# Holding two register counts at zero or above at each load in a graph kernel

## The chip, the cores and the metric

The kernel runs on one core of one Trainium2 chip. The metric is the device time of one execution in microseconds, the median of the runs shown. A core has five engines with instruction streams of their own: PE (TensorE), DVE (VectorE), ACT (ScalarE), POOL (GpSimd) and SP (SyncE). Each has a sequencer that reads its instructions in order, does register work, branches and semaphore waits itself, and hands the rest to its datapath.

## The reference

A block of four graph layers on x of 6250 nodes and 128 features, with 106250 edges (src, dst) sorted by dst. Each layer normalises the rows of x, computes h, and adds what it gets to x:

```python
# L0: hyperbolic layer      support = segment_sum(xt[src], dst)
# L1: graph attention       alpha = softmax over the edges of each dst; out = segment_sum(xw[src]*alpha, dst)
#                           then 25 steps of integrate-and-fire on out, mean of the spikes
# L2: typed message passing aggA = segment_sum(x[src]*m_t, dst); aggB = segment_sum(x[dst]*m_t, src), t < 4
# L3: two graph convolutions, out = segment_sum(h[src]*norm, dst), each with a layer norm
```

What costs time is the gather of rows by src for each edge and the sum of them by dst, six times over all edges, and a seventh walk over the edges for the attention.

## The kernel before

The 6250 nodes are 49 blocks of 128 rows, kept in SBUF. The edges are 832 tiles of 128, and four tiles are a chunk, so there are 208 chunks. A walk over the edges takes one chunk after the other, in a loop of 52 passes with four chunks written out in each (`RING` = 4 buffers). The walks are, in order, l0, g1, gb, l2, l2b, l3a and l3b.

In a walk of the plain kind (l0, l2, l2b, l3a, l3b), POOL issues four gathers per chunk (line 550: 128 rows each, by the indices in `IDX`) into one of four buffers of `GATHERED`. ACT writes the indices of the chunk that will use the same buffer next (line 831). DVE makes a one-hot of each tile's destinations within a block of nodes (lines 1198 and 1204). PE multiplies one-hot and rows, four matmuls of fp32 per chunk (line 658). DVE adds the result to the block's rows (line 1220) and signals on its sequencer that the buffer is free (line 1242), for which POOL waits before it fills it again.

Since the edges are sorted, most chunks lie in one block of nodes; some reach into more. A table in SBUF (`RANGES`, or `RANGES_SRC` for l2b) holds four words for each chunk: how many further blocks it reaches into (`more`), how many further blocks came before it in the walk (`before`), and its first block. Every engine that needs them loads the four words into registers with `read` (line 302; the TENSOR_LOAD has line 303), and `block_values` (line 309) takes copies of three of them, of which only those that are used are emitted (line 306 in the trace). `others` (line 315) branches past the loop over further blocks where `more` is zero, and waits in and after that loop are against `before + w + 1` and the like.

PE loads the table in l0, gb, l2, l2b, l3a and l3b, DVE in all seven walks, and ACT in g1 and gb.

Walk g1 gathers attention rows, and PE (line 715), ACT (line 884) and DVE (line 1478) take the maximum of each destination's scores; DVE signals a free buffer at line 1505. Walk gb has no gather by POOL: SP brings back the rows that g1 kept. For each chunk DVE runs a chain of its own: `score` (load of the table for chunk c + 2, wait for PE's spread of the block's attention terms, line 723, reduction at line 1534, four small operations at lines 1555 to 1561), `weigh` (line 1565, after ACT's exponential, line 952), the one-hot of chunk c + 1 (line 1198) and the addition of chunk c (line 1220). Between gb and l2 lie the spiking steps (lines 1611 to 1624 on DVE), the dense products of layer 2, and POOL's writing of a second edge list.

Of the kernel before, what the change touches and what calls it, by code (L numbers as in the profile page):

```python
# [32 lines left out]
ALU = mybir.AluOpType  # L33
# [25 lines left out]
def program(nc, x, src, dst, etype, weight, w0, b0, w1, att_src, att_dst, b1,  # L59
# [55 lines left out]
    with ctx:  # L115
# [181 lines left out]
        def ranges(eng, sets=2):  # L297


            regs = [[eng.alloc_register(f"range_{eng.engine.name}_{p}_{k}") for k in range(REGS)] for p in range(sets)]  # L300

            def read(c, p=0, table=RANGES):
                eng.load(regs[p], table[0:1, bass.ds(c * REGS, REGS)])  # L303

            def values(p, names):
                return [eng.snap(r, min_val=0, max_val=b) for r, b in zip(regs[p], names)]  # L306

            def block_values(p):
                return values(p, (NB, NB * NCH, NB - 1))

            def blocks(c, table=RANGES):
                read(c, 0, table)
                return block_values(0)

            def others(p):

                return eng.If_ne(regs[p][0], 0)

            return read, blocks, block_values, others

# [280 lines left out]
        def _(pe):  # L601
# [32 lines left out]
            def dense(name, count, w):  # L634
# [3 lines left out]
                with pe.Fori(0, NG) as g:  # L638
# [10 lines left out]
                    last.then_inc(dn.mm, 1)  # L649

            read, blocks, block_values, others = ranges(pe, RING)

            def sums(rows, ready, k, p):
# [143 lines left out]
        def _(act):  # L797
# [72 lines left out]


            read, blocks, block_values, others = ranges(act)
            act.wait_ge(s_drow, 64)
            wk = walks["g1"]
# [160 lines left out]
        def _(dve):  # L1035
# [95 lines left out]
            dve.sem_inc(s_info, 1)  # L1131

            read, blocks, block_values, others = ranges(dve, RING)

            def split(source, scratch, parts):
# [576 lines left out]
```

## Time and profile before

| what | value |
|---|---|
| median of the runs shown | 9433.94 us |
| lowest and highest of 3 runs | 9428.69 and 9439.14 us |
| profiled execution, its span | 11044.3 us |
| profiled execution, any other time of its own | the profile gives none beside the span |
| mean granted TensorE clock in the profile | 0.568 of full speed |
| DVE, POOL, PE busy in the span | 36%, 53%, 36% |

The profiled execution is 1610 us longer than the median run. The page counts an engine as busy in datapath instructions only; register, branch, semaphore and DMA-issuing instructions are not in the shares. They can be read one line at a time, in the view of one source line, which lists them under the engine's name with a q (DVEq, PEldq, ACTq).

### The profile page before, as it was taken

What the parts mean: (1) busy time and instruction counts of PE and PEld (TensorE: products, weight loads), DVE (VectorE), ACT (ScalarE), POOL (GpSimd) and SP (SyncE); (2) the same over time, 40 slices, a digit from 0 to 9 for tenths busy, and PEclk for the clock granted to TensorE, in tenths of its full rate; (3) what the DMA queues carried; (4) which work ended last, traced back from release to release, by engine and by line L of the source; (5) the groups of instructions that cost most, each with busy time, mean ns of one, the idle gap of its engine ahead of it and who ended that gap; (6) DMA issues with size and microseconds to landing.
All of it is one profiled execution on the core that took longest, in us unless ns stands there. A gap on an engine that the chain in (4) does not pass through costs nothing. (4 is left out here: it accounts for less than half of the span.)

```text
span 11044.3 us, 116200 instructions
## 1 busy us (share of the span) xinstructions
PE 4003.0 (36%) x18072; PEld 3408.2 (31%) x18073; DVE 3958.5 (36%) x9685; ACT 1410.5 (13%) x3057; POOL 5820.6 (53%) x5941
## 2 busy tenths in 40 slices
PE   1333423333345554321033443333333333333332
PEld 1333323333335552010033333333323333233332
DVE  5335664444445557920011111111122222422224
ACT  1000011111124445710000000000000000000000
POOL 0667744555430003777766666666645565356664
PEclk6555556666665555555556665555555555555555
DMA  1111103333332221000011111111111111111111
GB/s 42 43 42 42 44 25 92 93 90 91 89 88 81 81 81 36 1 21 21 7 54 52 53 53 47 42 42 43 43 39 40 41 42 42 35 41 42 42 43 41
DMA packets 364720, 548.58 MB, mean 50 GB/s; under 512 B 124102, under 2 KB 217114, under 8 KB 364650
## 3 DMA queue, kind: packets, MB, share of 16 engines
q0 software_dynamic: 186368, 330.08, 11.1%
q1 hardware_dynamic: 148330, 190.56, 5.6%
q10 hardware_dynamic: 29952, 27.28, 1.0%
q14 instruction: 60, 0.49, 0.0%
q8 instruction: 10, 0.16, 0.0%
HBM read 448.36 MB, written 99.13 MB: 50 GB/s over the span
## 5 line engine op out<-in xcount | busy, mean ns | idle before, releaser
L658 PE MATMUL PS<-GATHERED,OH 128*128 128x128 f32 (+1 forms) x10240 | 2403.2, 416 | 4359.3 <-issue 1547.1
L658 PEld LDWEIGHTS PS<-GATHERED,OH 128*128 128x128 f32 x10240 | 2145.9, 312 | 4664.6 <-issue 2130.2
L550 POOL DMA_INDIRECT GATHERED<-row_tab,IDX x2496 | 2464.6, 987 | 1899.6 <-issue 1030.8
L550 POOL DMA_INDIRECT GATHERED<-gat_tab,IDX x832 | 784.8, 943 | 898.4 <-DVEq L1505 509.8
L575 POOL DMA_INDIRECT list_dram<-REC_NOW,PLACE_NOW x832 | 912.5, 1097 | 313.8 <-issue 258.4
L550 POOL DMA_INDIRECT GATHERED<-typed_b_tab,IDX x832 | 817.9, 983 | 483.1 <-issue 241.0
L550 POOL DMA_INDIRECT GATHERED<-typed_tab,IDX x832 | 808.9, 972 | 479.6 <-issue 234.8
L715 PE MATMUL PS<-IDENT,GATHERED 128*128 128x128 f32 x3328 | 588.1, 355 | 968.6 <-DVEq L1505 823.1
L1220 DVE TENSOR_TENSOR X<-X,PS 128x128 f32 x512 | 146.6, 286 | 2013.7 <-remote 1305.8
L715 PEld LDWEIGHTS PS<-IDENT,GATHERED 128*128 128x128 f32 x3328 | 544.3, 188 | 1012.4 <-issue 1010.5
L1204 DVE TENSOR_SCALAR OH<-IOTA,DSTF,WF 128x128 f32 x2048 | 601.1, 361 | 678.5 <-issue 648.1
L658 PE MATMUL PS<-T,OH 128*128 128x132 f32 x2048 | 541.6, 446 | 343.5 <-DVE OH L1198 292.0
L1220 DVE TENSOR_TENSOR T<-T,PS 128x128 f32 x512 | 145.7, 285 | 1237.2 <-remote 688.6
L658 PEld LDWEIGHTS PS<-T,OH 128*128 128x128 f32 x2048 | 466.0, 330 | 376.7 <-DVE OH L1198 336.4
L569 POOL COPY PLACE_NOW<-PLACE 128x16 int32 (+1 forms) x52 | 12.1, 232 | 1059.0 <-DVE ACC L1220 1059.0
L831 ACT ACTIVATE IDX<-SRCF 128x4 int32 x816 | 167.5, 205 | 2648.9 <-DMA GATHERED<-row_tab,IDX 2500.9
L1478 DVE CUSTOM_DVE_ANT_0 H<-PS,EQ 128x512 f32<-128x512 f32 x520 | 328.1, 687 | 404.8 <-remote 296.0
L1478 DVE CUSTOM_DVE_ANT_0 H<-PS,SCR 128x512 f32<-128x512 f32 x504 | 318.1, 687 | 402.9 <-remote 339.7
L1198 DVE TENSOR_TENSOR OH<-IOTA,DSTF 128x512 f32 (+1 forms) x512 | 352.5, 688 | 90.0 <-issue 86.2
L1220 DVE TENSOR_TENSOR ACC<-ACC,PS 128x129 f32 (+1 forms) x512 | 146.9, 287 | 662.9 <-PE PS L658 294.1
L754 PE MATMUL PS<-ACC,WSB 128*128 128x448 bf16 x350 | 157.8, 555 | 283.3 <-ACT ACC L975 282.0
L1198 DVE TENSOR_TENSOR OH<-IOTA,REC 128x512 f32 (+1 forms) x256 | 177.4, 693 | 172.9 <-issue 171.3
(243 smaller groups left out, 3912.5 us busy)
## 6 DMA issues: line engine op xcount, KB each, us to landing
gat_rows<-GATHERED SPq DMA_DIRECT2D x208, 264.0 KB
GATHERED<-gat_rows SPq DMA_DIRECT2D x208, 264.0 KB, 2.8
GATHERED<-row_tab,IDX POOLq DMA_INDIRECT x2496
ROWI<-dst_rows ACTq DMA_DIRECT2D x208, 128.0 KB
ROWI<-dst_rows SPq DMA_DIRECT2D x208, 128.0 KB
GATHERED<-gat_tab,IDX POOLq DMA_INDIRECT x832
list_dram<-REC_NOW,PLACE_NOW POOLq DMA_INDIRECT x832
GATHERED<-typed_tab,IDX POOLq DMA_INDIRECT x832
```

Source lines behind the costliest of these rows:

```text
L550: pool.indirect_dma_start(out=rows, out_offset=None, in_=table, in_offset=bass.IndirectOffsetOnAxis(ap=IDX[:, k:k + 1], axis=0),).then_inc ...
L569: pool.tensor_copy(PLACE_NOW[:, now:now + BATCH], PLACE[:, bass.ds((2 * i + k) * BATCH, BATCH)]).then_inc(batch_copied, 1)
L575: pool.indirect_dma_start(out=list_dram, out_offset=bass.IndirectOffsetOnAxis(ap=PLACE_NOW[:, now + t:now + t + 1], axis=0), in_=REC_NOW[: ...
L658: last = mm(bank(p)[:, 0:r.shape[1]], onehot(p, t), r, start=(t == 0), stop=(t == CT - 1))
L715: last = nc.tensor.transpose(bank(HEADS * (u % 2) + h)[:, t * P:(t + 1) * P], col.to_broadcast([P, P]), IDENT[:, :])
L754: last = mm(SPIKES[:, k, :], IDB, SPK[t % 2][:, k * (GB * D // 2):(k + 1) * (GB * D // 2)], start=(t == 0), stop=(t == LIF_T - 1))
L831: nc.scalar.activation(IDX[:, u * CT:(u + 1) * CT], column[:, bass.ds((RING * (i + 1) + u) * CT, CT)], ACT.Copy).then_inc(wk.idx, 1)
L1198: return v.tensor_tensor(onehot(p, 0, CT).rearrange("p (t w) -> p t w", t=CT), IOTA[:, bass.ds(b * P, P)].rearrange("p (o w) -> p o w", o= ...
L1204: last = v.tensor_scalar(onehot(p, t), IOTA[:, bass.ds(b * P, P)], DSTF[:, bass.ds(c * CT + t, 1)], weights[:, bass.ds(c * CT + t, 1)], AL ...
L1220: return v.tensor_tensor(dest, dest, bank(p)[:, 0:F], ALU.add)
L1478: last = v.tensor_tensor_reduce(out=unused[h], in0=bank(HEADS * (u % 2) + h), in1=(EQ if u % 2 == 0 else SCR)[:, :], scale=1.0, scalar=-BI ...
```

## The change

The function `ranges`, which every engine calls once, allocates two more registers per set. After each load of the four words, `read` now computes max(word, 0) of the first two, `more` and `before`, into them, and `values` and `others` use the results in place of the loaded words. The third word, the first block, is used as loaded. The words in the table are zero or above already.

```diff
             regs = [[eng.alloc_register(f"range_{eng.engine.name}_{p}_{k}") for k in range(REGS)] for p in range(sets)]
+            counts = [[eng.alloc_register(f"count_{eng.engine.name}_{p}_{k}") for k in range(2)] for p in range(sets)]
 
             def read(c, p=0, table=RANGES):
                 eng.load(regs[p], table[0:1, bass.ds(c * REGS, REGS)])
+                for k in range(2):
+                    eng.reg_alu(counts[p][k], regs[p][k], 0, ALU.max)
 
             def values(p, names):
-                return [eng.snap(r, min_val=0, max_val=b) for r, b in zip(regs[p], names)]
+                return [eng.snap(r, min_val=0, max_val=b) for r, b in zip(counts[p] + regs[p][2:], names)]
 
             def others(p):
 
-                return eng.If_ne(regs[p][0], 0)
+                return eng.If_ne(counts[p][0], 0)
```

## Rows read from the trace of the kernel before

**Rows 1.** The page: its head, and busy us of each engine with instructions.

```profile
span 11044.3 us, 116200 instructions
PE 4003.0 (36%) x18072; PEld 3408.2 (31%) x18073; DVE 3958.5 (36%) x9685; ACT 1410.5 (13%) x3057; POOL 5820.6 (53%) x5941
```

**Rows 2.** The page's costliest groups, POOL's gathers: busy us, mean ns | idle before, releaser.

```profile
L550 POOL DMA_INDIRECT GATHERED<-row_tab,IDX x2496 | 2464.6, 987 | 1899.6 <-issue 1030.8
L550 POOL DMA_INDIRECT GATHERED<-gat_tab,IDX x832 | 784.8, 943 | 898.4 <-DVEq L1505 509.8
...
L550 POOL DMA_INDIRECT GATHERED<-typed_b_tab,IDX x832 | 817.9, 983 | 483.1 <-issue 241.0
L550 POOL DMA_INDIRECT GATHERED<-typed_tab,IDX x832 | 808.9, 972 | 479.6 <-issue 234.8
```

**Rows 3.** Windows of the six gather walks, line 550 alone: their sum in us.

```profile
sum 8029.00, POOL 4863.32; mean POOL 810.55
```

**Rows 4.** Timeline in l3b: start, us, engine, line, operation, [idle before].

```profile
10013.47 0.95 POOL L550 DMA_INDIRECT GATHERED<-row_tab,IDX  x1 [0.30 <-issue]
```

**Rows 5.** Line 306 from 9108 to 9118 us: ns min/median/max, first and last start.

```profile
L306 DVEq FUSED_REGOPS  x2: 698/1046/1395, 9111.1 to 9116.7; - x2
```

**Rows 6.** Windows, walk gb: us, busy us of PE, PEld, DVE, ACT, POOL, clock, DMA.

```profile
3245.00:4283.00 1038.00, 583.31 (x3072) 521.13 (x3072) 561.73 (x1858) 415.27 (x721) 0.39 (x3) 0.50 0.29 81
```

**Rows 7.** Waits of DVE in walk gb: us in total, times, longest.

```profile
DVE ACC L1220 <- PE PS L658: 117.2, 51, 2.4
DVE AT_EDGE L1534 <- PE PS L723: 90.3, 50, 5.4
DVE AT_EDGE L1534 <- issue: 87.4, 157, 1.1
...
DVE T L1565 <- ACT T L952: 2.0, 1, 2.0
```

**Rows 8.** DVE's sequencer from 3808.0 to 3809.1 us, by line, columns as in rows 5.

```profile
L1242 DVEq EVENT_SEMAPHORE  x1: 21/21/21, 3808.0 to 3808.0; - x1
L303 DVEq FUSED_REGOPS  x1: 64/64/64, 3808.1 to 3808.1; - x1
L303 DVEq TENSOR_LOAD <-RANGES x1: 345/345/345, 3808.2 to 3808.2; - x1
L306 DVEq FUSED_REGOPS  x1: 47/47/47, 3808.6 to 3808.6; - x1
L54 DVEq ALU_OP  x2: 40/40/40, 3808.7 to 3809.0; - x2
L54 DVEq FUSED_REGOPS  x1: 53/53/53, 3808.8 to 3808.8; - x1
L56 DVEq EVENT_SEMAPHORE  x2: 21/21/21, 3808.8 to 3808.9; - x2
L1534 DVE TENSOR_REDUCE AT_EDGE<-PS x1: 259/259/259, 3809.0 to 3809.0; 128x32 f32<-128x96 f32 x1
```

**Rows 9.** Register instructions in walk gb at lines 306 and 54, columns as above.

```profile
L306 DVEq FUSED_REGOPS  x625: 47/93/111, 3246.2 to 4282.5; - x157
L306 PEldq FUSED_REGOPS  x415: 32/38/141, 3250.9 to 4278.5; - x139
...
L54 DVEq ALU_OP  x1068: 40/40/45, 3257.8 to 4264.9; - x178
```

**Rows 10.** Timeline of DVE in walk gb: the reduction inside a pass and after its turn.

```profile
3809.01 0.26 DVE L1534 TENSOR_REDUCE AT_EDGE<-PS 128x32 f32<-128x96 f32 x1 [0.45 <-issue]
...
3812.74 0.26 DVE L1534 TENSOR_REDUCE AT_EDGE<-PS 128x32 f32<-128x96 f32 x1 [0.67 <-issue]
```

**Rows 11.** The page's DMA queue of instructions, and the group that starts a spiking pass.

```profile
q14 instruction: 60, 0.49, 0.0%
L1611 DVE MEMSET ACC<- 128x896 f32 x7 | 5.6, 805 | 14.3 <-issue 13.3 <-DVEq L1598 1.0
```

## The prediction

> **What bounds the kernel now.** I read the profile in the order in which it narrows the question: span and busy shares, the costliest groups, the stretches, and then the register instructions themselves, because the change adds nothing else. The span is 11044.3 us and no engine is busy for more than 53% of it [rows 1]. The runs shown take 9433.9 us in the median, 1610 us less than the profiled span, so I first had to find out where the profile makes the kernel slower. Register instructions that elsewhere take 40 to 110 ns take 698 to 1395 ns in some short stretches of the trace, one after the other [rows 5, 9]. Those stretches lie in the gather walks. I take them for a cost of recording, since the runs without a profile have no room for them; that is read from the times and is not shown.
>
> What bounds the six gather walks (l0, g1, l2, l2b, l3a, l3b) without that cost? POOL issues 4992 gathers in them, 2496 + 832 + 832 + 832, with 2464.6 + 817.9 + 808.9 + 784.8 = 4876.2 us busy [rows 2], and 0.30 us pass between one gather and the next even where POOL waits for nobody [rows 4]. Its own pace is thus 4876.2 + 4992 x 0.30 = 6374 us. The six walks fill 8029 us of the profiled span [rows 3], so everything else fills 11044.3 - 8029.0 = 3015 us. If everything else costs the same in a plain run, the walks have 9433.9 - 3015 = 6419 us there. That is POOL's own pace plus 45 us, or 7.5 us for each walk's start and end. So in a plain run POOL sets the time of the six walks, and PE, DVE and ACT, which read the chunk table there, run beside it.
>
> The seventh walk, gb, is different. POOL does nothing in it (0.39 us busy), and it takes 1038 us for 208 chunks, 4.99 us each [rows 6]. DVE is busy for 561.7 us of it, and what it waits for [rows 7] is the next view. Ahead of the first reduction of a chunk (L1534) it waits 157 times for "issue", that is for its own sequencer, and 50 times for PE's spread matmuls (L723). ACT is hardly ever late for it (2.0 us, once). DVE is therefore a serial chain here: its sequencer in three chunks of four, PE in the rest. None of the stretches with slow register instructions lies in gb: there the copies after the load take 47 to 111 ns on DVE and 32 to 141 ns on PE at most [rows 9].
>
> **The change part by part.** Each load of a chunk's four words is followed by two register operations, max(word, 0) into two further registers, and the waits, loops and branches use those. Nothing is taken away and no queue is passed; what waits behind the new operations is the next instruction of the same sequencer. There are 208 loads per walk and engine, plus a few at the ends: PE in six walks, DVE in all seven, ACT in g1 and gb.
>
> In the gather walks the operations lie beside POOL. POOL takes 4 x (0.99 + 0.30) = 5.2 us per chunk [rows 2, 4], and two operations on each of two engines add less than 0.4 us to chains that have to end only before the ring of four buffers comes round. I cost them at nothing there, except at the ends of a walk, where a read on DVE and one on PE lie on the path: six times some 0.17 us, 1 us in all. If that cover were gone, they would cost what the third rival says.
>
> In gb the read is on the path. Between the signal that ends one chunk (L1242, 3808.0) and the reduction that starts the next (L1534, 3809.0) the sequencer runs eight instructions of 21 + 64 + 345 + 47 + 40 + 53 + 21 + 21 = 612 ns [rows 8], and DVE itself idles for the last 0.45 us, put down to "issue" [rows 10]. The eight steps took 0.9 to 1.1 us (starts are printed to 0.1 us), so 36 to 61 ns lie between two instructions; four of the eight gaps hold a wait or a signal, so I take 36 for two plain register instructions. One more instruction in that row delays the reduction by all of its time.
>
> What the two operations become is not in the trace. The kernel's neighbouring register operations appear as one FUSED_REGOPS: the two copies right after the load are one instruction of 47 ns [rows 8]. So I expect the two max to make one more such instruction, 47 + 36 = 83 ns. From below, they could join the copies' instruction: its forms run from 47 to 111 ns on DVE [rows 9], so joining costs 0 to 64 ns. From above, they stay two ALU_OPs of 40 ns [rows 9]: 2 x (40 + 36) = 152 ns. A gain has no row: no instruction and no wait goes. I take 83, the row nearest to it, the copies.
>
> In the 50 chunks where DVE waits for PE, the delay is PE's own read ahead of L723: 38 ns for the like instruction [rows 9] and a gap of 36 to 61, which is 74 to 99 ns; DVE's 83 is then hidden in the wait, and I count 83 again. ACT's two operations are covered by its slack in gb. The sum: 208 x 83 ns = 17.3 us in gb and 1 us at the ends of walks, 18.3 us. Made against the profiled span that is 11044.3 + 18 = 11063 us, too small a change to be read from a span with 1600 us of recording in it; against the median it is 9433.9 + 18.3 = 9452 us, +0.19%.
>
> The rows give an ALU_OP on DVE as 40 ns and at least 36 more to the next [rows 8, 9]. The Trainium skill, "Runtime: NRT & Kernel Launch", section on instruction fetch mechanics, speaks of an issue floor of about 20 cycles per instruction. At the 0.96 GHz that "Advanced Engine Details and Errata" (Clock Domains) gives for DVE's sequencer that is 21 ns as an estimate, and one added instruction per chunk would cost 4.4 us in gb, 9438 us. The trace has no plain register instruction with its gap near 21 ns.
>
> **The rivals.**
> First, the two operations stay apart. Then DVE's path in gb grows by 152 ns per chunk, 31.6 us, and the kernel takes 9434 + 33 = 9467 us, +0.35%: slower. It decides once a read costs over 86 ns, since 0.2% is 18.9 us and 1 us falls at the ends. For it: single ALU_OPs are common on DVE. Against it: adjacent copies are fused.
>
> Second, they join the copies. Then a read costs 0 to 64 ns, 0 to 13 us in all; I take 6, or 9440 us. For it: longer FUSED_REGOPS exist. Against it: a member that must wait for another's result, as the copies wait for the max here, may not be free.
>
> Third, the gather walks are not covered by POOL after all, and DVE's or PE's chain sets part of their time. Fully exposed, 6 x 208 x 83 ns = 104 us more, 9556 us. For it: POOL waited for DVE's L1242 or L1505 in the profile. Against it: the sum above leaves 45 us for everything that is not POOL's pace.
>
> Fourth, code placement. In the one loop with a visible pause at its start, the spiking stage, DVE idles 13.3 us for "issue" ahead of six of its seven groups, 2.2 us each [rows 11]. If the longer program gave gb's loop that pause, 51 passes x 2.2 = 112 us would come on top, 9564 us; if it took the pause from the spiking stage, 13 us would go, which with the 18 leaves 9439 us. In gb the turn of the loop shows no such pause: 0.67 us of idle ahead of L1534 against 0.45 us inside it [rows 10], and the whole run moved only 0.49 MB over the larger instruction queue [rows 11]. This is the rule of the skill's page "Runtime: NRT & Kernel Launch" (instruction fetch mechanics) that a taken branch to a page outside the fetched window stalls; the trace agrees in that only the longest loop pauses.
>
> That the change does not do what it says, because the counts are never negative, touches only the values, not the instructions.
>
> **How the numbers follow.** A measurement of this kernel tells about 0.2% from no change, 18.9 us. One fused instruction: 0.50, 9452 us, from 9446 to 9459 with the bounds of gap and of PE's step; it falls on either side of 0.2%, somewhat more often below. Joined with the copies: 0.25, 9434 to 9447. Apart: 0.12, 9464 to 9472. Walks exposed: 0.06. Loop pause in gb: 0.04. Some gain that no row shows: 0.03. Slower by over 0.2%: 0.44 (0.22 of the first case, and the apart, exposed and pause cases). Within 0.2%: 0.53. Faster: 0.03. The range, 9434 to 9470, leaves out the exposed, the pause and the gain cases and tails of the others, 0.19 together.
>
> **What would show it.** In the changed trace: one more FUSED_REGOPS per load on DVE, PE and ACT near L303 (or longer ones, or ALU_OPs); gb about 17 us longer than 1038, with more idle ahead of L1534 for "issue" and the same busy time; POOL's gathers and their 0.30 us unchanged. A gb that grows by less than 10 or more than 25 us puts the price wrong; a median that moves by more than gb does puts the cover of POOL wrong.

## The result, and the profile after

The changed kernel takes 9444.25 us in the median of 20 runs (9431.44 to 9453.01), the kernel before 9428.47 us (20 runs, 9416.4 to 9439.14): a ratio of 1.0016, with a 95% interval of 1.0009 to 1.0022. That is 15.8 us more, where 18.3 were forecast. The sum came out nearly right, but the runs below show that two of its terms were mis-sized in opposite senses, and that two terms of opposite sign were missing.

The page of the changed kernel, its head and the busy times:

```profile
span 9446.3 us, 117503 instructions
PE 4176.8 (44%) x18072; PEld 3493.1 (37%) x18073; DVE 3954.8 (42%) x9685; ACT 1420.5 (15%) x3057; POOL 5830.1 (62%) x5941
```

Counts of datapath instructions are as in [rows 1], and so are the busy times but for PE, which is busy 174 us more at a mean granted clock of 0.554 (0.568 before). 1303 instructions are new, all of them register work: 1197 on DVE and 106 on ACT. The span is 1598 us shorter than that of before, although the kernel takes longer. None of the register instructions of 0.7 to 1.4 us is left, and this profiled execution took as long as plain runs do. The long ones thus belong to the one profiled execution of the kernel before; that the recording made them, as supposed, fits but is not shown. Spans of before and after can't be set against each other in the gather walks. In gb, which had none, they can. POOL's groups on the page (busy us, mean ns | idle before, releaser), which answer to [rows 2]:

```profile
L553 POOL DMA_INDIRECT GATHERED<-row_tab,IDX x2496 | 2457.9, 985 | 1239.6 <-issue 943.6
L578 POOL DMA_INDIRECT list_dram<-REC_NOW,PLACE_NOW x832 | 921.3, 1107 | 289.3 <-issue 250.7
L553 POOL DMA_INDIRECT GATHERED<-gat_tab,IDX x832 | 784.9, 943 | 405.5 <-issue 229.7
L553 POOL DMA_INDIRECT GATHERED<-typed_b_tab,IDX x832 | 824.0, 990 | 261.2 <-issue 224.0
L553 POOL DMA_INDIRECT GATHERED<-typed_tab,IDX x832 | 810.1, 974 | 253.6 <-issue 238.3
```

What is left of POOL's idle time ahead of a gather is "issue" (1635.7 us), the tables' loads at the starts of walks (370 us), and steps of some 0.3 us put down to a signal. POOL's waits for the buffers that DVE frees (us in total, times, longest), before:

```profile
POOL GATHERED L550 <- DVEq L1242: 969.9, 295, 8.6
```

and after:

```profile
POOL GATHERED L553 <- DVEq L1245: 121.6, 389, 3.3
```

The 121.6 us are 0.31 us each, which is POOL's ordinary gap. The reading that POOL's own pace sets the six gather walks is borne out.

Walk gb, DVE's first reduction of each chunk (count: ns min/median/max, first and last start in us). In the kernel before:

```profile
L1534 DVE TENSOR_REDUCE AT_EDGE<-PS x256: 256/258/259, 3250.5 to 4275.1; 128x32 f32<-128x96 f32 x128
```

and in the changed one:

```profile
L1537 DVE TENSOR_REDUCE AT_EDGE<-PS x256: 256/257/259, 2624.2 to 3665.9; 128x32 f32<-128x96 f32 x128
```

From first to last start that is 1024.6 us before and 1041.7 after: 17.1 us more. DVE's sequencer in one chunk of the changed gb, by line, which answers to [rows 8]:

```profile
L1245 DVEq EVENT_SEMAPHORE  x1: 21/21/21, 3649.7 to 3649.7; - x1
L304 DVEq FUSED_REGOPS  x1: 81/81/81, 3649.8 to 3649.8; - x1
L304 DVEq TENSOR_LOAD <-RANGES x1: 342/342/342, 3649.9 to 3649.9; - x1
L306 DVEq FUSED_REGOPS  x1: 151/151/151, 3650.3 to 3650.3; - x1
L54 DVEq ALU_OP  x2: 40/42/45, 3650.4 to 3650.8; - x2
L54 DVEq FUSED_REGOPS  x1: 53/53/53, 3650.6 to 3650.6; - x1
L56 DVEq EVENT_SEMAPHORE  x2: 21/21/21, 3650.5 to 3650.7; - x2
L1537 DVE TENSOR_REDUCE AT_EDGE<-PS x1: 257/257/257, 3650.8 to 3650.8; 128x32 f32<-128x96 f32 x1
```

No instruction has been added to this row. The two max and the two copies are one instruction with four members, recorded under the line of the max (L306), and it takes 151 ns where the copies alone took 47. (The members are counted from the code; no separate instruction of the two copies is left after a load.) All of gb's loads have it so, on DVE and on PE:

```profile
L306 DVEq FUSED_REGOPS  x207: 145/151/153, 2625.7 to 3665.6; - x104
L306 PEldq FUSED_REGOPS  x207: 125/170/180, 2624.6 to 3663.5; - x104
```

In the gather walks it is otherwise on DVE. There the two max are an instruction of their own, ahead of one of 85 ns that stood behind the load before, and they make nearly all of the new instructions; on PE they join the copies again, whose instruction took 38 ns. In l2 of the changed kernel:

```profile
L306 DVEq FUSED_REGOPS  x184: 46/53/53, 4963.2 to 5899.6; - x184
L306 PEldq FUSED_REGOPS  x184: 120/120/126, 4963.7 to 5897.5; - x184
```

DVE's waits in gb (us in total, times, longest), which answer to [rows 7]:

```profile
DVE AT_EDGE L1537 <- issue: 104.1, 158, 1.1
DVE AT_EDGE L1537 <- PE PS L726: 90.7, 50, 5.6
DVE SCORE L1558 <- DVE AT_EDGE L1537: 65.4, 160, 0.5
```

The wait for its own sequencer grew by 16.7 us, and 158 x 0.104 = 16.4. The wait for PE's spread did not grow (90.3 before).

### The profile page after: what moved, and what is told of

The parts are those of the page before. It is cut to its first block, busy times and chain, and to the rows that moved or that the text cites. A ratio compares the mean times of both kernels' runs of the same rounds, so it can differ in the third digit from the quotient of the medians.

```text
span 9446.3 us, 117503 instructions
## 1 busy us (share of the span) xinstructions
PE 4176.8 (44%) x18072; PEld 3493.1 (37%) x18073; DVE 3954.8 (42%) x9685; ACT 1420.5 (15%) x3057; POOL 5830.1 (62%) x5941
## 4 chain that ended last, share of the span: by engine, by line
issue 26%; POOL 21%; PE 20%; DVE 18%; DVEq 8%; DMA 5%; ACT 1%; SPq 0%; POOLq 0%; ACTq 0%
PE PS L661 17%; POOL GATHERED L553 11%; POOL list_dram L578 9%; DVE H L1481 3%; DVE OH L1207 3%; DVEq L304 2%; DVE OH L1201 2%; PE PS L718 1%; DMA GATHERED<-row_tab,IDX 1%; DVE SM L1059 1%; DMA GATHERED<-gat_tab,IDX 1%; DMA GATHERED<-typed_tab,IDX 1%; DVE T L1049 1%; DVE EX L1406 1%; DMA GATHERED<-typed_b_tab,IDX 1%
## 5 line engine op out<-in xcount | busy, mean ns | idle before, releaser
L661 PE MATMUL PS<-GATHERED,OH 128*128 128x128 f32 (+1 forms) x10240 | 2579.5, 433 | 3506.4 <-issue 1640.8
L661 PEld LDWEIGHTS PS<-GATHERED,OH 128*128 128x128 f32 x10240 | 2252.3, 324 | 3890.8 <-issue 2101.3
L578 POOL DMA_INDIRECT list_dram<-REC_NOW,PLACE_NOW x832 | 921.3, 1107 | 289.3 <-issue 250.7
L834 ACT ACTIVATE IDX<-KEYF 128x4 int32 x204 | 41.8, 205 | 1499.3 <-DMA GATHERED<-typed_tab,IDX 1499.3
```

Source lines behind the costliest of these rows:

```text
L578: pool.indirect_dma_start(out=list_dram, out_offset=bass.IndirectOffsetOnAxis(ap=PLACE_NOW[:, now + t:now + t + 1], axis=0), in_=REC_NOW[: ...
L661: last = mm(bank(p)[:, 0:r.shape[1]], onehot(p, t), r, start=(t == 0), stop=(t == CT - 1))
L834: nc.scalar.activation(IDX[:, u * CT:(u + 1) * CT], column[:, bass.ds((RING * (i + 1) + u) * CT, CT)], ACT.Copy).then_inc(wk.idx, 1)
```

## The experiments

The runs below came in three groups, each on another chip beside new runs of the kernel before, which took 9460.8, 9441.0 and 9457.5 us there in the median. So kernels are compared by their ratio to the kernel before in the same group, and the times of whole kernels that the expectations name are to be read against it.

**The place of the max.** In the first one the max takes the place of the copy at each use, so that no step is added. In the next two that is done on DVE alone, and on PE and ACT alone.

```diff
-                for k in range(2):
-                    eng.reg_alu(counts[p][k], regs[p][k], 0, ALU.max)
...
-                return [eng.snap(r, min_val=0, max_val=b) for r, b in zip(counts[p] + regs[p][2:], names)]
+                out = []
+                for k, b in enumerate(names):
+                    r = regs[p][k]
+                    if k < 2:
+                        r = eng.alloc_register(f"held_{eng.engine.name}_{next(held)}")
+                        eng.reg_alu(r, regs[p][k], 0, ALU.max)
+                    out.append(eng.snap(r, donate=k < 2, min_val=0, max_val=b))
+                return out
```

On all engines:

> The max stands where the copies stood: each use takes max(word, 0) into a register of its own instead of copying an already clamped one, so no register step is added to the kernel before, and 'others' branches on the loaded word. Theory: the 15.8 us are the longer register instruction after DVE's load in walk gb (151 ns in place of 47). Here it should be two steps again, 46 to 53 ns, so gb takes 1025 to 1027 us between its first and last reduction and the kernel 9428 to 9431 us, ratio 1.000. Rival 1, a max costs more than a copy wherever it stands, or the longer instruction stream costs time: 9440 to 9445 us, ratio 1.0015.

Measured: ratio 1.0003 (0.9994 to 1.0012), gb 1026.3 us, 1.7 more than before, and DVE's wait for its sequencer

```profile
DVE AT_EDGE L1543 <- issue: 89.6, 157, 1.1
```

The clamp as such costs nothing that can be told in the whole kernel; the longer instruction costs gb's time. On DVE alone:

> The max in place of the copy on DVE alone; PE and ACT clamp after the load as in the changed kernel. Theory (the cost is on DVE's sequencer in gb): 9428 to 9433 us, gb 1025 to 1029 us. Rival 2 (PE's or ACT's longer register instruction, 170 and 136 ns in gb, carries the cost): 9440 to 9445 us, gb 1038 to 1042 us. In the some 50 chunks in which DVE waits for PE's spread, PE's added step of about 130 ns could leave up to 50 x 0.13 = 6.5 us.

Measured: ratio 0.9996 (0.9987 to 1.0005), gb 1028.7 us. On PE and ACT alone:

> The counterpart: PE and ACT take the max in place of the copy, DVE clamps after the load as in the changed kernel. Theory: no gain but what PE gives in the 50 chunks in which DVE waits for it: 9438 to 9445 us, gb 1037 to 1042 us. Rival 2: 9428 to 9433 us, gb 1025 to 1028 us.

Measured: ratio 1.0039 (1.0025 to 1.0053), gb 1039.6 us. Of gb's 17.1 us, PE's longer step is thus worth some 2 (1041.7 - 1039.6; 1028.7 - 1026.3) and DVE's some 13, and 1.7 stay with the max in the copies' place. PE's 2 us fit its instruction after the load, which has three copies in gb. In the kernel before, in the chunk of [rows 8]:

```profile
L306 PEldq FUSED_REGOPS  x1: 135/135/135, 3809.2 to 3809.2; - x1
```

It grew from 135 to 170 ns, and 50 x 0.035 = 1.8 us. But the kernel as a whole became slower than the changed one, which neither theory allowed. Something outside gb gets better when PE clamps after the load.

**More steps in gb.** Two more max at DVE's load in gb:

```diff
+                for k in range(more):
+                    eng.reg_alu(counts[p][k % 2], counts[p][k % 2], 0, ALU.max)
...
-                read(c, u)
+                read(c, u, more=2)
```

> The changed kernel with two more max steps (of the clamped counts with zero) at DVE's load in walk gb alone; its register instruction there has six members in place of four. Theory, each member past the second costs about 52 ns (47 ns with two copies, 101 with three, 151 with the two max and two copies): some 255 ns, 158 chunks x 0.104 = 16 us more than the changed kernel, 9460 us, gb 1058 us, ratio 1.0034. Rival 3, the 104 ns are paid once, because a copy waits there for the result of a max, and further members cost some 5 to 10 ns as between the forms of 47, 53, 57 and 64 ns: 9445 to 9448 us, gb 1042 to 1045 us.

```profile
L306 DVEq FUSED_REGOPS  x207: 189/195/197, 2628.1 to 3675.0; - x104
```

and DVE's wait for its sequencer:

```profile
DVE AT_EDGE L1539 <- issue: 110.8, 158, 1.2
```

Measured: ratio 1.0025 (1.0015 to 1.0035), gb 1048.7 us. The two members cost 44 ns, between the two theories, and gb grew by 7.0 us over the changed kernel: 158 x 0.044 = 7.0. So gb follows DVE's step after the load chunk by chunk, in 158 chunks and not in 208.

**The spiking stage.** In the profiles so far a pass of the spiking stage took 61.0 us where DVE's code ahead of its loop was as long as before, and 63.3 us where it had the 19 more instructions of the clamp. The changed kernel again, then with the head of that loop put back to its place among the blocks of 128 instructions, and the reverse, the first experiment's kernel with 19 signals ahead of the loop:

```diff
-            with dve.Fori(0, NG) as g:
+            with nc.Fori(0, NG, engines=[dve.engine], head_slot={dve.engine: 108}) as g:
```

```diff
+            for k in range(19):
+                dve.sem_inc(padded, 1)
```

> The changed kernel itself, on the same chip as the three that follow. In the profiles so far gb is 17 us longer than before with the clamp on DVE, and the seven passes of the spiking stage take 63.3 us each in place of 60.95 in every kernel whose stream on DVE has the 19 more instructions ahead of that loop: 7 x 2.35 = 16.5 us. Theory 2 (both count): about 33 us more than the kernel before, ratio 1.0035. Theory 1 (gb alone): 17 us, ratio 1.0018.

> The changed kernel with the head of DVE's loop over the spiking passes put at the place among the blocks of 128 instructions that it has in the kernel before, by a branch over padding. Theory 2: a pass takes 61.0 us again, gb stays at 1040 us, the kernel takes 15 to 17 us less than the changed one, ratio 1.0018 to before. Theory 1: no difference from the changed kernel.

> The kernel with the max in place of the copies on all engines (gb as before), with 19 signals on a semaphore of their own on DVE ahead of the spiking loop, so that its head stands where it does in the changed kernel. Theory 2: a pass takes 63.3 us, the kernel 16 us (and 1 us for the signals) more than before, ratio 1.0018, with gb at 1026 us. Theory 1: ratio 1.000 to 1.0003.

Measured: 1.0016 (1.0007 to 1.0025), 1.0009 (1.0000 to 1.0018) and 1.0014 (1.0005 to 1.0023). The group that starts a pass, in the changed kernel:

```profile
L1614 DVE MEMSET ACC<- 128x896 f32 x7 | 5.6, 805 | 28.8 <-issue 28.8
```

and with the head put back:

```profile
L1614 DVE MEMSET ACC<- 128x896 f32 x7 | 5.6, 805 | 17.6 <-issue 17.6
```

Inside a pass instructions are brought in by transfers that come 127 to 130 instructions apart, and the loop's place among these blocks costs DVE 2.3 us for each turn (63.3 against 61.0); the seven starts differ by 11.2 us, since there are six turns and the branch over the padding makes the first start 2.6 us later. The Trainium skill, "Runtime: NRT & Kernel Launch" (Instruction fetch mechanics), says that a taken branch to a page outside the fetched window stalls; these three kernels agree, since only the place of the loop differs. But only about half of it reaches the end: 1.0016 to 1.0009 is 7 us (5.5 by the two medians, 9457.62 and 9452.08), with intervals that overlap, not 15 to 17. In the third kernel, too, the passes took 63.4 us with gb at 1025.8 us. DVE's passes are not what the next stage waits for. POOL writes the second edge list beside them, from gb's end on (832 writes, L578), and walk l2 starts 0.3 us after the last write: 1242.1 us after gb's last reduction in the changed kernel, 1233.6 with the head put back. Why the list is longer shows in two views of one write. In the changed kernel POOL (start us, us, operation, [idle before]) and then DVE:

```profile
4050.97 10.24 POOL L578 DMA_INDIRECT list_dram<-REC_NOW,PLACE_NOW  x1 [2.06 <-issue]
```

```profile
4059.22 1.16 DVE L1627 SCALAR_TENSOR_TENSOR ACC<-ACC 128x448 f32<-128x448 f32 x2
4063.33 1.09 DVE L1631 TENSOR_SCALAR T<-PS 128x896 f32 x1 [2.96 <-PE PS L757]
```

With the head put back:

```profile
4050.94 1.66 POOL L578 DMA_INDIRECT list_dram<-REC_NOW,PLACE_NOW  x1 [2.06 <-issue]
```

```profile
4050.63 1.15 DVE L1627 SCALAR_TENSOR_TENSOR ACC<-ACC 128x448 f32<-128x448 f32 x2
4054.73 1.09 DVE L1631 TENSOR_SCALAR T<-PS 128x896 f32 x1 [2.96 <-PE PS L757]
```

The same write stands until 0.8 us after DVE's row of operations ends, at 4060.4 in the one and at 4051.8 in the other: 8.6 us, as much as the stretch and the sum of all the writes grew (912.2 to 920.8 us). The other held-up writes end in the same way: all 205 writes of the changed kernel's list that took over 1.2 us end 0.83 or 0.84 us after an operation of DVE ends.

**More steps in the gather walks.** Eight more max at each load there, on PE, DVE and ACT, none in gb:

```diff
-            def read(c, p=0, table=RANGES):
+            def read(c, p=0, table=RANGES, more=MORE):
...
+                for k in range(more):
+                    eng.reg_alu(counts[p][k % 2], counts[p][k % 2], 0, ALU.max)
```

> The changed kernel with eight more max steps at every load of the six gather walks, on PE, DVE and ACT, and none more in gb. At some 52 ns a step the register work after a load grows by some 0.4 us on each engine, four times the change itself. Theory (POOL's pace covers it): each of the six walks stays within 10 us of 6 x 1067 us, POOL's gaps stay 0.30 us, and only the ends of the walks grow, 6 x 0.8 = 5 us; the kernel is between 9440 and 9470 us. Rival (exposed): 6 x 208 x 0.4 = 500 us more.

Measured: ratio 1.0068 (1.0054 to 1.0082), 9508 us, above the 9440 to 9470 of the theory and far from the rival. The steps turned out cheaper than expected: in l2 DVE's register work after a load is 111 + 75 ns in two instructions where it was 53 in one, so some 0.17 us more with the gap between them, 208 us over six walks if it were exposed. The six walks together took 6426.4 us against 6405.6 in the changed kernel, with POOL's gaps between gathers unchanged (0.30 us). They are covered, but the walks are 21 us longer, 19 of them in gathers that took longer (4902.2 us in sum against 4882.8). Another 26 us came from the edge list: the loop of the spiking stage now stood so that a pass took 59.0 us without a pause, and the stretch to l2 was 1268.2 us, longer than with slower passes. With 3 us in gb these make the 50 us between the two medians. Both were followed up in the last group.

**An earlier read in gb, the spiking loop, and PE alone.** The read of gb moves behind the reduction of the chunk before:

```diff
-                read(c, u)
...
                 at_edges(AT3, 2 + u % 2).then_inc(scored, 1)
+                if more_chunks:
+                    read(c + 1, (u + 1) % RING)
                 hold(dve, scored, 5 * c + 2)
```

> The changed kernel with the spiking loop's head where it stands in the kernel before, and with DVE's read of gb taken out of the row of steps ahead of the reduction: it now stands right behind the reduction of the chunk before, where DVE's sequencer waits some 0.23 us for that reduction's signal. Theory (the row ahead of the reduction sets gb in three chunks of four): 0.68 us of register steps leave that row, 0.08 us of copies stay, some 0.35 us come back as a later start of the small operations: 0.25 us x 158 = 40 us less in gb (20 to 60), gb 980 to 1022 us, the kernel 0.2 to 0.6% under the changed one. Rival (the sequencer's sum over a chunk sets gb, wherever the steps stand): gb stays at 1035 to 1045 us.

Measured: ratio 0.9973 (0.9962 to 0.9983), gb 1008.0 us. DVE's waits:

```profile
DVE SCORE L1559 <- DVE AT_EDGE L1537: 112.1, 160, 0.8
DVE AT_EDGE L1537 <- PE PS L726: 100.6, 62, 5.4
DVE AT_EDGE L1537 <- issue: 16.7, 52, 0.6
```

The wait ahead of the reduction falls from 104.1 to 16.7 us, 47 come back behind it (112.1 against 65.4), 10 in the wait for PE's spread (100.6 against 90.7), and 34 us are gained in gb, as in the ratios (1.0009 without the early read). This kernel has the clamp and is faster than the changed kernel and the kernel before. With the max in the copies' place on DVE:

> The same early read, with the max in place of the copies on DVE and after the load on PE and ACT. The load alone is moved (0.49 us), the two max stay ahead of the reduction as one step of 53 ns. Theory: gb some 36 us (20 to 60) under the 1029 us of the same form without the early read, the kernel at a ratio of 0.993 to 0.998 to before. Rival as before: ratio 0.9996.

Measured: ratio 0.9976 (0.9966 to 0.9986), gb 1003.1 us: 26 us less than without the early read, and no better in all than the kernel above.

> As the early read with the clamp after the load, but the spiking loop's head is left where the code ahead puts it, four slots behind the changed kernel's, the first slots of a block of 128. The loop then lies in three blocks in place of four, and a pass should take 59.0 us as in the run with more steps in the walks (61.0 with the head moved, 63.3 in the changed kernel). Theory 3 (POOL's writing of the second edge list, which runs beside the spiking stage from the end of gb until l2 can start, sets that stretch, and its writes are held up by DVE): the stretch from gb's last reduction to l2's first gather is 1260 to 1270 us, against 1234 with passes of 61.0 and 1242 with 63.3. Rival (DVE's passes set the stretch): 14 us less than with the head moved, 1220 us.

Measured: ratio 1.0008 (0.9999 to 1.0017), 33 us over the same kernel with the head moved. The passes took 58.9 us and the stretch to l2 1269.2 us against 1234.6, as theory 3 has it. The pages count the transfers of instructions, in the changed kernel and here; here none comes after the first pass, in a loop of the same 358 instructions:

```profile
q14 instruction: 61, 0.50, 0.0%
```

```profile
q14 instruction: 31, 0.25, 0.0%
```

One write, on POOL and then on DVE:

```profile
4023.63 46.10 POOL L578 DMA_INDIRECT list_dram<-REC_NOW,PLACE_NOW  x1 [2.06 <-issue]
```

```profile
4067.76 1.15 DVE L1629 SCALAR_TENSOR_TENSOR ACC<-ACC 128x448 f32<-128x448 f32 x2
4071.86 1.09 DVE L1633 TENSOR_SCALAR T<-PS 128x896 f32 x1 [2.96 <-PE PS L757]
```

The write stood for most of a pass and ended 0.8 us after DVE's row of operations did. A faster loop on DVE made the kernel slower, since that write got through only when DVE paused.

> The changed kernel with the max in place of the copy on PE alone. Theory 4 (PE's longer register step after its load shifts PE's and with it DVE's work against POOL's gathers, which take 944 ns alone and up to 1460 ns beside DVE's one-hot; with the longer step fewer are held up): the kernel takes 12 to 25 us more than the changed one, ratio 1.003 to 1.0042, all of it in l0, l2 and l2b, whose gathers are held up by some 185 us in sum in place of 163 to 172. Rival (it is ACT's form, or chance of a single run): ratio 1.0010 to 1.0022.

Measured: ratio 1.0037 (1.0023 to 1.0051), 20 us over the changed kernel by the ratios. Line 553 (here 563) in the windows of the six gather walks, their sum, as [rows 3]. In the changed kernel:

```profile
sum 6405.60, POOL 4882.77; mean POOL 813.80
```

With the max in the copies' place on all engines:

```profile
sum 6425.00, POOL 4902.09; mean POOL 817.02
```

With it on PE alone:

```profile
sum 6445.60, POOL 4922.12; mean POOL 820.35
```

In this last execution every gather took 3 ns more, 4992 x 3 = 15 us (more on that at the end), which leaves some 25 us over the changed kernel. In l0, l2 and l2b gathers were held up by 192 us in sum against 168, taking g1's as undisturbed, where theory 4 had 185 against 163 to 172. ACT's form was the same in both, and the kernel with PE and ACT changed came out alike (1.0039), so it is PE's step. How a register step on PE changes the length of POOL's gathers is seen in l2 of the changed kernel, on POOL and on DVE:

```profile
4961.62 1.19 POOL L553 DMA_INDIRECT GATHERED<-typed_tab,IDX  x1 [0.30 <-issue]
...
4965.61 1.29 POOL L553 DMA_INDIRECT GATHERED<-typed_tab,IDX  x1 [0.30 <-issue]
...
4968.46 0.94 POOL L553 DMA_INDIRECT GATHERED<-typed_tab,IDX  x1 [0.30 <-issue]
```

```profile
4961.29 0.69 DVE L1201 TENSOR_TENSOR OH<-IOTA,SM 128x512 f32 x1 [0.68 <-issue]
...
4965.40 0.69 DVE L1201 TENSOR_TENSOR OH<-IOTA,SM 128x512 f32 x1 [0.73 <-issue]
...
4968.82 0.69 DVE L1201 TENSOR_TENSOR OH<-IOTA,SM 128x512 f32 x1 [0.72 <-issue]
```

A gather that starts 0.2 or 0.3 us after a one-hot takes 1.2 to 1.3 us; one that starts before it takes 0.94. Over the 254 one-hots of that walk it is so throughout: a gather takes 1357 to 1403 ns where it starts 0.1 to 0.2 us behind a one-hot, 1112 to 1209 at 0.3 to 0.4, 940 to 947 at 0.6 to 0.7, and 940 to 961 where it starts ahead of it and behind no other. (Within 0.1 us behind, both lengths occur.) What fixes the length is the one-hot's end: all 108 gathers of that walk that are held up to over 1.0 us end 0.81 or 0.82 us after a one-hot ends, nearly the 0.83 us of the list's writes. So the sum depends on where DVE's one-hot falls within POOL's beat, and PE's step ahead of its matmuls moves DVE's work of the chunk. That the longer step on PE gave shorter gathers in sum (881, 815 and 826 us in l0, l2 and l2b against 890, 827 and 836, of which 2.5 each are the 3 ns) is what these kernels show; nothing makes that direction general. The Trainium skill, "SBUF — State Buffer" (SBUF: two separate sides), says that a DVE operation with two SBUF inputs and a GpSimd one that reads SBUF exclude each other for the whole instruction, whichever starts first. The trace agrees for the gather that comes second, which ends a fixed time after the one-hot; the one-hot that comes second keeps its 0.69 us.

## Why the prediction was right, and where its steps were not

**What bounds the kernel.** Right. In the changed kernel's two profiles the six walks take 6400 and 6406 us (6419 by subtraction in the prediction), gb is a chain of DVE's sequencer in three chunks of four, and the two operations went where the time was expected: gb grew by 17.1 us, with DVE's busy time unchanged.

**The price of a read in gb.** The step failed twice, and the errors cancelled. First the form: in gb the two max did not become an instruction of their own (47 + 36 = 83 ns; on DVE they did in the plain walks, where it costs nothing) but joined the copies, which was the second rival, and joining cost 104 ns, above that rival's 0 to 64. The bound was taken from the range of whole forms at one line (47 to 111 ns), when what was wanted was the price of two more members: two copies took 47 ns, the two max alone 53, all four together 151, and two more 44 on top. What happened is thus the form that had a chance of 0.25, at a price outside its bounds. Second the number of chunks: 208 were counted, on the reasoning that PE's own longer read would delay DVE in the 50 chunks where DVE waits for PE. The 38 ns taken there for PE's like instruction are the median of a line with two kinds; the one after the load took 135 ns and became 170, 35 more where 74 to 99 were counted. DVE's wait for PE stayed at 90 us, and taking PE's step away shortened gb by 2 us in all, so the count should have been 158 and a small term for PE. 208 x 83 = 17.3 and 158 x 104 + 2 = 18.4 are nearly the same, and that is luck.

**The gather walks.** "Beside POOL, at nothing" was right for what it was based on: POOL's 0.30 us between gathers did not change, and some three times the steps did not expose them. What the step left out is that the length of a gather itself depends on when DVE's one-hot runs. The term is of the change's own size: about 19 us less than with the max in the copies' place (6405.6 against 6425.0), in the changed kernel's favour. How the kernel before stands to these two is taken up with the ledger.

**Code placement.** The fourth rival named the loop of the spiking stage, priced a pause lost there at 13 us of gain, and put a pause gained at gb. It was the spiking loop that gained one: 2.3 us for each turn. The prediction took the pause for a matter of the longest loop; the same loop ran without one where it began with a block (the run with 31 transfers). Its cost at the end was some 9 us (1242.1 against 1233.6 or, in the kernel of the first experiment, 1232.8), because POOL's edge list covers that stage. That cover had not been named.

**The ledger.** In us; gb from its first to its last reduction, then from there to l2's first gather, then the six walks by POOL's gathers (a star: every gather 3 ns longer in that execution, 15 us in all). The first row is the second profile of the changed kernel, from the runs of the spiking stage, which the views of the spiking stage and of l2's gathers show too; the second row is the profile of the result.

| kernel | ratio | gb | to l2 | six walks |
|---|---|---|---|---|
| changed | 1.0016 | 1042.0 | 1242.1 | 6405.6 |
| changed, profile of the result | 1.0016 | 1041.7 | 1243.1 | 6400.4 |
| max at the copies, all engines | 1.0003 | 1026.3 | 1232.8 | 6425.0 |
| the same on DVE alone | 0.9996 | 1028.7 | 1234.1 | 6404.9 |
| the same on PE and ACT | 1.0039 | 1039.6 | 1245.5 | 6446.7* |
| the same on PE alone | 1.0037 | 1039.9 | 1245.8 | 6445.6* |
| two more max in gb | 1.0025 | 1048.7 | 1243.8 | 6426.1* |
| spiking loop's head put back | 1.0009 | 1042.2 | 1233.6 | 6409.8 |
| max at the copies, head as changed | 1.0014 | 1025.8 | 1242.8 | 6425.1 |
| eight more max in the walks | 1.0068 | 1045.2 | 1268.2 | 6426.4 |
| early read, head put back | 0.9973 | 1008.0 | 1234.6 | 6428.7* |
| early read, DVE's max at the copies | 0.9976 | 1003.1 | 1235.4 | 6421.6* |
| early read, head left | 1.0008 | 1008.1 | 1269.2 | 6402.5 |

The ratios are of all runs of a kernel to those of the kernel before beside them, the lengths of one profiled execution each. With 15 us off the starred rows, the walks fall into two groups by PE's form: 6400 to 6414 us in the eight profiles with one clamp after PE's load, 6425 to 6432 in the four with the max in PE's copies' place (eight more max give 6426). The only profile of the kernel before has the long register instructions in its walks, so the first experiment's kernel, which is level with it (1.0003), stands in. The changed kernel against it: walks -19, gb +16, gb's end to l2 +9, the rest +3 (762.6 against 759.9), together +8 by these two profiles. By the two ratios, 1.0016 and 1.0003, it is 12. What is left of that difference is within what runs of one kernel scatter (9431 to 9453 us). Between the kernels of the experiments the signs and places of the terms are shown, and the sizes of those outside gb are known to some 5 us. Against the kernel before, the term of the walks is argued and not shown: in its one profile the gathers take 4876.2 us in sum, as in the changed kernel (4876.9) and not as in the stand-in (4902.1), but beside a DVE that the long register instructions shifted. What speaks for a gain there is the sum: +17 and +9 alone would be 26 us, and the interval of the ratio, 1.0009 to 1.0022, is 8 to 21.

So the forecast of 9452 us held to 8 us, of which 5.5 are the median that it started from (9433.94 us of three runs, 9428.47 of twenty). That the change itself was met to 2.5 us has two grounds: a term of +17 was found, at a size that came out right by luck, and the terms that were not in it, some -19 and +9 to +12, nearly cancel, which is luck too. With PE's clamp in the copies' place the same reasoning would have given the same 18 us, and 34 to 36 were measured there.

## What to carry to other kernels

Price a register operation by what the instruction that it joins becomes (members 2 to 4 to 6: 47 to 53, 151, 195 ns on DVE here), and count only the chunks in which that sequencer is what the next engine waits for. The price does not go by the number of members alone (ten max took 111 + 75 ns in two instructions, three copies 135 on PE); what makes it is open, so read it from an instruction of the same members. Where a register load stands in a row of steps that an engine waits for, put it where the sequencer waits anyway: that gave 0.27% with the clamp in place. Below half a per cent, a change of a few instructions also moves the phase of engines against each other and the place of later loops among the blocks of code, by amounts of its own size; a kernel that differs only there (a head moved, signals added) tells these apart.

## What was not expected of the hardware

A gather of POOL is lengthened by a one-hot of DVE that started up to 0.6 us before it, and ends 0.82 us after that one-hot does, so its length is what is left of the one-hot and these 0.82 us. One write of the edge list stood for 46.1 us, until DVE paused. That write is the one that comes after 2.06 us of POOL's own "issue"; most other writes beside the same DVE operations took 1.3 us. An earlier write after 2.06 us of "issue" stood 5.4 us in the changed kernel and 2.7 with the head put back. Why this one can't get in between two operations of DVE, where the others do, stays open.

Every gather, in all tables, takes 3 ns more in some executions than in others, here in walk g1, where nothing holds it up. In the changed kernel and with the max moved on PE alone:

```profile
L553 POOL DMA_INDIRECT GATHERED<-gat_tab,IDX x832 | 784.9, 943 | 405.3 <-issue 229.4
```

```profile
L563 POOL DMA_INDIRECT GATHERED<-gat_tab,IDX x832 | 787.0, 946 | 405.2 <-issue 226.9
```

Over 4992 gathers that is 15 us, the size of the whole change, and as far as these runs show no kernel's doing. The two profiles of the changed kernel agree in it, but the early read with the head put back has the 3 ns and with the head left has not, and nothing but the place of a loop sets these apart. In three kernels without it (the max at the copies on all engines and on DVE alone, the early read with the head left) the profiled execution was 16, 25 and 17 us under the median of the kernel's runs, so many of their runs may have had it; that is not shown. Single profiles must be put on one footing in this before their walks are compared.
